# LayerNorm of a macaron transformer kernel: statistics of all sixteen tiles first, one finishing pass after them

**Profiler page.** The page is one execution under the profiler, slowest core; times in us unless marked ns, Lnnn a source line. Parts: engine busy times, 40 slices in busy tenths (PEclk is TensorE's granted clock), DMA queues, the critical chain, the costliest instruction groups (busy, mean ns, idle before and its releaser), DMA issues.

```text
span 5037.7 us, 58933 instructions; the slowest of 8 cores (5013.9 to 5037.7 us)
## 1 busy us (share of the span) xinstructions
PE 2635.7 (52%) x18326; PEld 1258.7 (25%) x18326; DVE 1573.3 (31%) x3733; ACT 1519.8 (30%) x1782; POOL 365.7 (7%) x256
## 2 busy tenths in 40 slices
PE   1347633527566634377612576235376666344775
PEld 0034301213333311144200343011133333111441
DVE  1221142653433322221212211436533333232212
ACT  0105511322555521007201055113235555110171
POOL 0000001650000000000000000026500000000000
PEclk7566556767777767685555655567687777676755
DMA  3040104012111130320141301040121111304102
GB/s 100 21 69 1 24 27 82 30 44 59 35 19 34 22 59 17 53 44 1 49 135 30 58 1 26 27 82 32 46 53 34 35 18 22 59 17 76 21 1 88
DMA packets 354721, 208.23 MB, mean 41 GB/s; under 512 B 291670, under 2 KB 300118, under 8 KB 354418
## 3 DMA queue, kind: packets, MB, share of 16 engines
q1 hardware_dynamic: 332402, 160.41, 12.5%
q0 software_dynamic: 22016, 44.05, 5.3%
HBM read 114.20 MB, written 79.76 MB: 39 GB/s over the span
## 4 chain that ended last, share of the span: by engine, by line
PE 32%; DVE 23%; ACT 17%; DMA 11%; issue 10%; SPq 4%; DVEq 1%; ACTq 1%; POOL 0%; POOLq 0%
ACT big_b L907 6%; ACT big_b L577 5%; PE pw L928 5%; SPq L202 4%; PE pw L887 3%; PE pw L597 3%; DMA lnx_d<-qk_bf 3%; PE pw L1010 3%; PE pw L508 2%; PE pw L335 2%; DVE stats L317 2%; PE pw L748 2%; PE pw L565 2%; ACT scr L320 2%; PE pw L337 2%
## 5 line engine op out<-in xcount | busy, mean ns | idle before, releaser
L907 ACT ACTIVATE big_b<-pw,c 128x1024 bf16<-128x1024 f32 x576 | 641.2, 1113 | 664.0 <-PE pw L896 415.0
L577 ACT ACTIVATE big_b<-pw 128x1024 bf16<-128x1024 f32 x512 | 523.8, 1023 | 774.1 <-PE pw L565 749.1
L928 PE MATMUL pw<-vstrips,big_b 128*128 128x129 bf16 x4352 | 431.8, 255 | 432.4 <-ACT big_b L907 189.2
L725 PE MATMUL pw<-big_b,reg_a 128*128 128x512 bf16 x1024 | 283.8, 444 | 354.6 <-ACT scr L800 188.3
L928 PEld LDWEIGHTS pw<-vstrips,big_b 128*128 128x128 bf16 x4352 | 328.1, 114 | 564.8 <-issue 564.6
L320 ACT ACTIVATE scr<-x_res 128x1024 f32<-128x1024 f32 x96 | 101.4, 1056 | 1203.4 <-DVE stats L318 1203.4
L335 PE MATMUL pw<-scr,c 128*1 128x512 f32 x128 | 119.4, 1035 | 637.0 <-DVE qk_bf L333 637.0
L597 PE MATMUL pw<-vstrips,big_b 128*128 128x65 bf16 x4096 | 307.7, 241 | 156.4 <-ACT big_b L577 98.1
L887 PE MATMUL pw<-qk_strm 64*128 64x256 bf16 x2304 | 320.0, 330 | 31.7 <-DMA vstrips<-vhat_d 31.3
L597 PEld LDWEIGHTS pw<-vstrips,big_b 128*128 128x128 bf16 x4096 | 237.8, 126 | 359.6 <-issue 359.6
L565 PE MATMUL pw<-qk_strm 64*128 64x256 bf16 x2048 | 297.8, 403 | 8.5 <-issue 8.5
(11 more groups left out here) (165 smaller groups left out, 3025.0 us busy)
## 6 DMA issues: line engine op xcount, KB each, us to landing
lnx_d<-qk_bf SPq DMA_DIRECT2D x96, 256.0 KB
x_res<-x SPq DMA_DIRECT2D x2, 8192.0 KB
y<-x_res SPq DMA_DIRECT2D x2, 8192.0 KB
vstrips<-vhat_d SPq DMA_DIRECT2D x16, 516.0 KB
big_b<-ffn_wqT POOLq DMA_DIRECT2D x4, 2048.0 KB, 19.2
big_b<-ffn_wkT POOLq DMA_DIRECT2D x4, 2048.0 KB, 23.3
big_b<-ffn_wvT POOLq DMA_DIRECT2D x4, 2048.0 KB, 14.8
zhat_d<-zstrip SPq DMA_DIRECT2D x16, 512.0 KB
```

Source lines behind the costliest of these rows:

```text
L577: P.act(lambda e, pw=pw, g=g: e.activation(out=self.big_b[:, (g % 4) * 1024:(g % 4) * 1024 + 1024], in_=pw[:, 0:1024], func=AF.Exp, scale= ...
L725: P.pe(lambda e, tt=tt, fc=fc, half=half, bank=bank, wb=wb: e.matmul(bank[:, 0:512], self.reg_a[:, fc * S + tt * 128:fc * S + (tt + 1) * 128],
L907: P.act(lambda e, pw=pw, g=g: e.activation(out=self.big_b[:, (g % 4) * 1024:(g % 4) * 1024 + 1024], in_=pw[:, 0:1024], func=AF.Exp, scale= ...
L928: vst=vst, first=first, last=last: e.matmul(ob[:, qi * 129:(qi + 1) * 129], self.big_b[:, (g % 4) * 1024 + hi * 512 + ki * 256 + qi * 128: ...
```

**Timings so far.**

| | before |
|---|---|
| time, median of 2 runs | 5066.48 us (5063.3 to 5069.67) |
| profiled execution, time | 5039.19 us |
| profiled execution, span of the slowest core | 5037.7 us |
| mean granted TensorE clock, slowest core | 0.658 |
| busy: TensorE, VectorE, ScalarE | 52%, 31%, 30% |
| chain that ended last: PE, DVE, ACT, DMA, issue, SP queue | 32%, 23%, 17%, 11%, 10%, 4% |
| stores `lnx_d<-qk_bf` | 96 of 256 KB |
| share of `DMA lnx_d<-qk_bf` in the chain | 3% |
| `DVE stats L317` idle before it, most for `DMA lnx_d<-qk_bf` | 282.9 us, 190.6 us |

**Task.**

```python
def _layernorm(x, axis=-1, eps=1e-5):
    m = jnp.mean(x, axis=axis, keepdims=True)
    v = jnp.var(x, axis=axis, keepdims=True)
    return (x - m) / jnp.sqrt(v + eps)

x = x + 0.5 * ffn(_layernorm(x))     # router: mean over the sequence
x = x + attn(_layernorm(x))
x = x + 0.5 * ffn(_layernorm(x))
```

**Modification.**

`_ln_tile` keeps only the two sums, and writes them to columns of their own for each tile. A new `_ln_finish` computes mean and reciprocal deviation for all 16 tiles in operations on 128x16, then normalizes and stores tile by tile, with `qk_bf` and `pt` in turn as the buffer; VectorE waits for the store of two tiles before, and with the router for the products of the present tile. It ends with the transposes. `emit_ln` and both output projections call it after their tiles; the block behind a projection still issues its own transposes (`_ln_transposes` in `emit_attn` and `emit_ffn` is as it was).

```diff
 def _ln_tile(self, tt, with_router):
-        P.dve(lambda e, xt=xt, mu=mu: e.reduce_sum(mu, xt, axis=AX.X), inc=False)
-        P.dve(lambda e, mu=mu: e.tensor_scalar(mu, mu, 1.0 / D, None, ALU.mult), inc=False)
+        P.dve(lambda e, xt=xt, tt=tt: e.reduce_sum(st[:, 192 + 2 * tt:193 + 2 * tt], xt, axis=AX.X))
         P.wait("act", self.DVE, self.DVE.n)
-        av = P.act(lambda e, xt=xt, sq=sq: e.activation(
-            out=self.scr2[:, 0:D], in_=xt, func=AF.Square, accum_out=sq))
+        P.act(lambda e, xt=xt, tt=tt: e.activation(
+            out=self.scr2[:, 0:D], in_=xt, func=AF.Square,
+            accum_out=st[:, 193 + 2 * tt:194 + 2 * tt]))
+
+    def _ln_finish(self, with_router):
...
+        rstd = m2
+        st_ms = [None, None]
+        for tt in range(NT):
+            xt = self.x_tile(tt)
+            slot = (self.qk_bf if tt % 2 == 0 else self.pt)[:, 0:D]
+            if st_ms[tt % 2] is not None:
+                P.wait("dve", st_ms[tt % 2][0], st_ms[tt % 2][1])
+            if with_router:
+                P.dve(lambda e, xt=xt, tt=tt: e.tensor_scalar(
+                    self.scr[:, 0:D], xt, mu[:, tt:tt + 1], rstd[:, tt:tt + 1],
+                    ALU.subtract, ALU.mult), inc=False)
+                dv = P.dve(lambda e, slot=slot: e.tensor_copy(slot, self.scr[:, 0:D]))
+                P.wait("pe", self.DVE, dv)
+                P.pe(lambda e, tt=tt: e.matmul(self.pb[6][0:1, 0:512], self.inv2048_col,
+                                               self.scr[:, 0:512], start=(tt == 0), stop=(tt == NT - 1)), inc=False)
+                P.pe(lambda e, tt=tt: e.matmul(self.pb[7][0:1, 0:512], self.inv2048_col,
+                                               self.scr[:, 512:1024], start=(tt == 0), stop=(tt == NT - 1)))
+                P.wait("dve", self.PE, self.PE.n)
+                P.wait("sp", self.PE, self.PE.n)
+            else:
+                P.dve(lambda e, xt=xt, tt=tt, slot=slot: e.tensor_scalar(
+                    slot, xt, mu[:, tt:tt + 1], rstd[:, tt:tt + 1],
+                    ALU.subtract, ALU.mult))
+            P.wait("sp", self.DVE, self.DVE.n)
+            st_ms[tt % 2] = P.dma("sp", self.lnx_d.rearrange("(t p) f -> t p f", p=128)[tt], slot)
+        self._ln_transposes()
...
-        stv = P.dma("sp", self.lnx_d.rearrange("(t p) f -> t p f", p=128)[tt],
-                    self.qk_bf[:, 0:D])
-        P.wait("dve", stv[0], stv[1])
-        P.wait("act", stv[0], stv[1])
...
 def emit_ln(self, b, with_router, tag=""):
         for tt in range(NT):
             self._ln_tile(tt, with_router)
-        self._ln_transposes()
+        self._ln_finish(with_router)
...
 # at the end of emit_ffn_out and of emit_attn_out
+        if fuse_ln is not None:
+            self._ln_finish(with_router=(fuse_ln == "router"))
```

More of the change, by code:

```diff
@@ L314, in _ln_tile @@
         xt = self.x_tile(tt)
-        mu, m2, var, sd, rstd, sq = (st[:, 128:129], st[:, 129:130], st[:, 130:131],
-                                     st[:, 131:132], st[:, 132:133], st[:, 133:134])
-        P.dve(lambda e, xt=xt, mu=mu: e.reduce_sum(mu, xt, axis=AX.X), inc=False)
-        P.dve(lambda e, mu=mu: e.tensor_scalar(mu, mu, 1.0 / D, None, ALU.mult), inc=False)
+        P.dve(lambda e, xt=xt, tt=tt: e.reduce_sum(st[:, 192 + 2 * tt:193 + 2 * tt], xt, axis=AX.X))
         P.wait("act", self.DVE, self.DVE.n)
-        av = P.act(lambda e, xt=xt, sq=sq: e.activation(
-            out=self.scr2[:, 0:D], in_=xt, func=AF.Square, accum_out=sq))
@@ L322, in _ln_tile @@
-        P.wait("dve", self.ACT, av)
[L323 to L342, removed]
@@ L343, in _ln_tile @@
-        P.wait("sp", self.DVE, self.DVE.n)
-        if with_router:
-            P.wait("sp", self.PE, self.PE.n)
-        stv = P.dma("sp", self.lnx_d.rearrange("(t p) f -> t p f", p=128)[tt],
-                    self.qk_bf[:, 0:D])
-        P.wait("dve", stv[0], stv[1])
-        P.wait("act", stv[0], stv[1])
+        P.act(lambda e, xt=xt, tt=tt: e.activation(
+            out=self.scr2[:, 0:D], in_=xt, func=AF.Square,
+            accum_out=st[:, 193 + 2 * tt:194 + 2 * tt]))
+    def _ln_finish(self, with_router):
+        P = self
+        st = self.stats
+        P.wait("dve", self.ACT, self.ACT.n)
+        pairs = st[:, 192:224].rearrange("p (a b) -> p a b", b=2)
+        mu = st[:, 224:240]
+        m2 = st[:, 240:256]
+        P.dve(lambda e: e.tensor_scalar(mu, pairs[:, :, 0:1], 1.0 / D, None, ALU.mult), inc=False)
+        P.dve(lambda e: e.tensor_scalar(m2, pairs[:, :, 1:2], 1.0 / D, None, ALU.mult), inc=False)
+        P.dve(lambda e: e.tensor_mul(st[:, 136:152], mu, mu), inc=False)
+        dv = P.dve(lambda e: e.tensor_sub(m2, m2, st[:, 136:152]))
+        P.wait("act", self.DVE, dv)
+        P.act(lambda e: e.activation(out=st[:, 136:152], in_=m2, func=AF.Ln, bias=self.lneps_col))
+        av = P.act(lambda e: e.activation(out=m2, in_=st[:, 136:152], func=AF.Exp,
+                                          scale=-0.5, bias=self.lnzero_col))
+        P.wait("dve", self.ACT, av)
+        rstd = m2
[24 more added lines that the diff above has]
+        self._ln_transposes()
```

**Outcome.** Change in run time: -9.3%.

The kernel takes 4604.29 us (median of 11 runs, 4585.69 to 4648.19) instead of 5071.25 us (median of 10). The ratio is 0.9075, 95% interval [0.9052, 0.9098]: 9.25% of 5071 us, or 469 us, are gone. One of the 11 runs, 4648.19 us, fell in a slower state in which the cores of one die are granted a lower clock (0.640 to 0.653), and the ratio leaves it out. The profiled execution took 4617.1 us, with a span of 4615.5 us on its slowest core, whose mean granted clock was 0.651; before the change the slowest core had 0.656 (the 0.658 of the table before is core 0's).

A forecast was written before the change was run, and what follows sets the result against it. No engine is full: each tile is one serial chain, and VectorE starts the next only after the store. Gains of 2 x (82 + 66 + 91 - 58) = 362 us give 4704; with a third of 120 us for clock, 4665 us, between 4570 and 4730.

The forecast's parts named there:

- The first LayerNorm: First LayerNorm: sums pass about 22 us, small operations about 3, finishing 90; about 120 of 204 us, a gain of 82.
- a third of 120 us: Mean's products in four stages: closer together, some run at the higher clock, up to 120 us more; a third counted.
- four times 90 us: Finishing passes with products, first LayerNorm and attention output: 5.6 us a tile with the handover, 90 us a pass.
- The second set of transposes: FFN and attention outputs: transposing twice costs 24.79 us to issue, about 29 with landing and barrier, four times.
- The projections: Attention output: projection 63 us if TensorE never waits, 167 instead of 258, gain 91; FFN output: 85 instead of 151, gain 66.
- The way to no gain: Fused stages: second transposes last 49 us, 96 finishing tiles still wait 2.3 us; 61 us left, 5005 us; within 2%: 0.04.

**Why the prediction was right, and which terms were off.**

The forecast was 4665 us, between 4570 and 4730; measured were 4604.29 us.

**The cause.** Before, every tile ran its whole LayerNorm as one chain over VectorE, ScalarE, TensorE and a store, and the next tile waited for its end: 9.4 to 16 us a tile, 96 times. After, the sums run as a pass of their own, the small operations run once for 16 tiles, and only normalization, products and store are left in the chain. That this, and not the second buffer, is the main cause is shown by two halves: the second buffer alone, put into the kernel before, gained 136 us (4918.05 us); the pass of sums alone, with one buffer, gained 241 us (4818.35 us), and that with the transposes issued twice, which alone costs 94 us. Counted the other way round, on top of the other half, the second buffer is worth 228 us and the pass of sums 333 us: larger either way. Within it the small operations are a large piece: done tile by tile again, they took 193 us back (4789.23 us). 1.94 us times the 64 tiles with products are 124 us of that; the rest lies in the 32 plain tiles, and in the products, which ran at the lower clock again (1.9 us a pair).

**Why the halves do not add up.** 136 + 241 is 377 us, of 469. In the attention output before, the store was hidden behind the projection's products, so a second buffer brought nothing there; once the projection runs ahead, the store of each of its 32 tiles stands in the open (with one buffer 60 of the 64 tiles with products wait for a store), 2.3 us each, and the second buffer hides it again: an estimate of 74 us that only both together bring. The clock is the second piece: with the pass of sums and one buffer all products of the mean together were busy 239 us, with both halves 199 us. Against these two stands that a buffer saves less in a plain tile of the finishing pass (1.6 us) than it did in one before (2.2 us).

**The first LayerNorm.** Forecast were 120 of 204 us; measured were 103.90 and 102.18 us. The pass of sums with the small operations took 24.6 us (49.61 to 74.18), as the forecast had it (25 us). The finishing pass took 79.2 us and 77.6 us, not 90 us, and 5 us of reserve were not needed.

**The clock.** The products of the mean were forecast to come partly to the higher clock, worth a third of 120 us. The four finishing passes with products, as windows of the trace of the kernel after (A:B, us, then PE, PEld, DVE, ACT, POOL, granted clock, DMA share, GB/s):

```profile
74.18:153.40 79.22, 47.06 (x64) 5.16 (x64) 24.11 (x32) 0.00 (x0) 0.00 (x0) 0.74 0.13 50
...
1792.93:1868.20 75.27, 43.48 (x64) 4.98 (x64) 24.10 (x32) 0.00 (x0) 0.00 (x0) 0.73 0.13 52
2374.84:2452.40 77.56, 45.72 (x64) 5.08 (x64) 24.10 (x32) 0.00 (x0) 0.00 (x0) 0.70 0.13 51
4081.93:4164.40 82.47, 50.55 (x64) 5.54 (x64) 24.09 (x32) 0.00 (x0) 0.00 (x0) 0.60 0.12 48
```

They sum to 314.5 us, 45 us under the four times 90 us that the forecast took for products all at the lower clock. Some 38 us of this are the clock (16 tiles of 5.5 us, as they are with slow products, make 88 us a pass) and 7 us were rounding; so the third of 120 us was about right. It was a guess all the same: nothing in the trace before told that share. Two runs fit it: with the tile at 7.7 us (one buffer) or at 7.4 us (small operations in each tile) the products fell back to the 1.2 GHz level, 1035 ns on average with the one buffer.

**The second set of transposes.** Forecast as a cost of 29 us each, 116 us in all; taking it out gained 94 us, give or take 17, so 23.5 us each. The mechanism was right. The forecast added some 4 us for landing and barrier to the 25 us of issue. In the FFN output after the change the first set went out at 596.74 us and the second from 622.25 us on, 25.5 us later with landing and barrier in it; and the first no longer had a barrier between itself and the last store, which gave 1.3 us back (2.3 us from store to transpose, against 3.6 us with one set).

**The projections.** In the attention output the pass of sums was forecast to be bound by TensorE, 63 us. It took 62.6 us in the first sequence (1728.1 to 1790.7) and 73.9 us in the second, where the granted clock of most of it was 0.81 instead of 0.98. In the timeline of the kernel after, two tiles of it:

```profile
1741.54 1.48 DVE L1034 TENSOR_TENSOR x_res<-x_res,pw 128x512 f32<-128x512 f32 x2 [0.65 <-PE pw L1025]
...
1745.00 1.48 DVE L1034 TENSOR_TENSOR x_res<-x_res,pw 128x512 f32<-128x512 f32 x2 [0.65 <-PE pw L1025]
```

A tile came every 3.46 us, and VectorE waited 0.65 us of that for TensorE. In the FFN output the two engines are level: 3.00 us a tile, with a wait of 0.19 us. That stage up to its last store took 79.2 us where 85 were forecast.

**The sum.** Summed over the three kinds of stage that the change touches (first LayerNorm, FFN output, attention output, in both sequences), the forecast gain was 402 us and the traces show 456: 22 us of the difference are the transposes (94 us instead of 116), 5 us the finishing passes with products, beyond the third that was counted. The last 27 us are what is left and were not measured one by one; reserves for the ends of the stages that nothing used are part of them, such as 5 us in each first LayerNorm, and the slow pass of sums in the second attention output, 11 us too long, counts against them. No step of the forecast fell, but it did not foresee that other stages lose: the two profiled executions differ by 422 us in span, 34 us less than these stages gained. The way to no gain, with the store wait left in every tile and 49 us for a second set, did not come about: with one buffer the kernel still took 4818.35 us.

**Two fixed costs.** In the chain of waits most `lnx_d` stores, of 256 KB, stand with 2.0 to 2.1 us. The Trainium skill (DMA: Bandwidth & Descriptors, section "Anatomy of one DMA — SWDGE (gpsimd) path") puts the fixed cost of a DMA on that path at about 2.0 us, mostly the receipt of the written data, and adds the bytes at 436 GB/s: an estimate of 2.6 us for one of these stores by its fit. The trace agrees with that only in part: the stores here are issued by SyncE, and their whole time is about that fixed cost, with no 0.6 us for the bytes on top. The small operations on 128x16 took 0.17 us each and those on 128x1 0.15 to 0.16 us: sixteen tiles cost nearly what one does. The Trainium skill (VectorE: DVE Perf Modes, section "The TRN2 errata — SBUF-src ops pay a fixed extra latency per instruction") says that these operations pay a fixed cost per instruction, which weighs most on small operands; the trace agrees.

**What to carry to other kernels.**

Where each tile runs a chain of short operations over several engines and the next tile waits for its end, split the loop: first the reductions of all tiles, then the operations on their columns once for all tiles, then what needs their results. Look at which wait would come next before pricing a buffer: a second one gained 136 us by itself and 228 us once the reductions had a pass of their own. When a call moves into a shared helper, look for the callers that still make it themselves; here that cost 94 us, a fifth as much as the whole gain.

**What the runs showed that was not expected.**

- In the FFN output's first pass TensorE was busy nearly all the time, and the granted clock stayed at 0.50, the 1.2 GHz level, throughout. In the attention output's first pass it was 0.98 in the first sequence and 0.81 in the second, where 49 products took 13.04 us instead of 10.74. Windows of the kernel after, columns as above:

```profile
515.60:564.00 48.40, 47.33 (x94) 7.24 (x96) 39.17 (x46) 16.26 (x29) 0.00 (x0) 0.50 0.00 0
1741.85:1790.00 48.15, 44.20 (x201) 19.95 (x204) 36.01 (x42) 15.89 (x29) 0.00 (x0) 0.98 0.00 1
4021.09:4074.00 52.91, 52.55 (x198) 21.97 (x202) 33.27 (x39) 13.79 (x24) 0.00 (x0) 0.81 0.00 0
```

  A busy TensorE in the profile is thus no sign of the higher clock; read the granted clock of the stage. What holds it at 0.50 there was not tried.
- One and the same wait, that of VectorE for a store, had three prices: before the change 2.2 to 2.6 us a tile in the first LayerNorm and the FFN output and nothing in the attention output, and in the finishing pass with one buffer about 2.2 us a tile with products, and the fall of their clock with it.
- The stages that gained run into one that lost: the attention of the first sequence, whose code is as before, took 1065 to 1082 us on the eight cores where it had taken 1046 to 1062, at a granted clock of 0.69 to 0.72 instead of 0.72 to 0.74. The cause stays open.
